# Moving the sum of two PSUM halves from POOL to DVE in an eight-core recommendation tower

### What does this kernel compute?

```python
for i in range(3):
    z = einsum('bmd,bnd->bmnd', x, hidden).reshape(B, -1, D)   # x: (512, 39, 32)
    cur = relu(einsum('bcd,co->bod', z, W[i]) + b[i][None, :, None])   # 200 outputs
    if i != 2:
        hidden, direct = cur[:, :100], cur[:, 100:]
    else:
        direct = cur
    finals.append(direct)
z = sum(concatenate(finals, axis=1), axis=-1)
h = relu(concatenate([z, dense_ctx], 1) @ W_top1 + b_top1)
h = relu(h @ W_top2 + b_top2)
y = h @ W_top3
```

### What was edited?

ACT copies the cross columns alone, into a buffer of half the size, and POOL's addition is gone. DVE adds the main columns to them, reading the main columns from PSUM; its addition stands in DVE's program behind the z_lo of the next pass's first unit, and waits for ACT's copy.

```diff
-        copied = sb(whole, "copied", [P, BLOCKS, 2 * MIX])
+        copied = sb(whole, "copied", [P, BLOCKS, MIX])
...
-            def add_cross(p):
-                pool.wait_ge(passes_copied, p + 1)
-                pool.tensor_tensor(copied[:, :, 0:MIX], copied[:, :, 0:MIX], copied[:, :, MIX:2 * MIX], ALU.add
-                                   ).then_inc(totals_made, 1)
...
             for p in range(LAST):
-                add_cross(p)
                 if GATHERED_FIRST + p < CHUNKS:
                     gather(GATHERED_FIRST + p)
...
-                columns = slice(0, MIX if p == LAST else 2 * MIX)
-                act.activation(copied[:, :, columns], mix[p % BANK_SLOTS][:, :, columns], ACT.Copy).then_inc(passes_copied, 1)
+                half = 0 if p == LAST else MIX
+                act.activation(copied[:], mix[p % BANK_SLOTS][:, :, half:half + MIX], ACT.Copy).then_inc(passes_copied, 1)
...
+            def add_main(p):
+
+                dve.wait_ge(passes_copied, p + 1)
+                dve.tensor_tensor(copied[:], mix[p % BANK_SLOTS][:, :, 0:MIX], copied[:], ALU.add
+                                  ).then_inc(totals_made, 1)
...
             for k in range(len(UNITS)):
                 if k + 1 < len(UNITS):
                     make_products(k + 1)
                 make_lo(k)
+                if ends_pass(k - 1):
+                    add_main(UNITS[k - 1][0])
                 if k in DVE_LO_BEHIND:
                     split_lo(W0_PIECES + DVE_LO_BEHIND[k])
```

### What does the profiler show before the change?

The page is one execution under the profiler, slowest core; times in us unless marked ns, Lnnn a source line. Parts: engine busy times, 40 slices in busy tenths (PEclk is TensorE's granted clock), DMA queues, the critical chain, the costliest instruction groups (busy, mean ns, idle before and its releaser), DMA issues.

```text
span 434.7 us, 6039 instructions; the slowest of 8 cores (422.8 to 434.7 us)
## 1 busy us (share of the span) xinstructions
PE 366.3 (84%) x2406; PEld 359.4 (83%) x2406; DVE 351.1 (81%) x195; ACT 226.7 (52%) x510; POOL 145.3 (33%) x99
## 2 busy tenths in 40 slices
PE   0087669579689898979877999999999999999992
PEld 0077659579689898979877999999999999999980
DVE  1253768879939999999993999999999999999710
ACT  1133446453443647465564465566766677676620
POOL 4777589981621412131254112020220202112000
PEclk9997887969969999999996999999999999999996
DMA  3776888961928383938370828398383744710000
GB/s 104 181 199 150 227 244 250 244 164 35 241 71 221 96 217 109 224 105 229 94 227 9 237 53 222 107 227 238 83 225 93 186 142 110 209 45 0 2 2 0
DMA packets 23941, 63.27 MB, mean 146 GB/s; under 512 B 7143, under 2 KB 12811, under 8 KB 23809
## 3 DMA queue, kind: packets, MB, share of 16 engines
q1 hardware_dynamic: 20995, 59.90, 52.0%
q10 hardware_dynamic: 2150, 2.67, 2.1%
q0 software_dynamic: 768, 0.32, 0.8%
HBM read 60.70 MB, written 2.17 MB: 145 GB/s over the span
## 4 chain that ended last, share of the span: by engine, by line
PE 56%; POOL 15%; DVE 15%; issue 6%; DMA 4%; ACT 1%; SPq 0%; DVEq 0%; ACTq 0%
PE mix L672 52%; DVE z L604 8%; DVE z_lo L610 6%; POOL activated L441 6%; POOL copied L427 5%; POOL gathered L417 4%; PE mix L690 2%; DMA factors<-x_rows 2%; DMA gathered<-table,table_rows 2%; DMA all_ids<-ids 1%; PE mix L720 1%; ACT copied L492 1%; POOL w_split L450 1%; POOL mixed L444 0%; ACT z_hi L484 0%
## 5 line engine op out<-in xcount | busy, mean ns | idle before, releaser
L672 PE MATMUL mix<-w_split,z_hi 126*128 126x400 f32 (+4 forms) x1166 | 233.7, 352 | 21.3 <-ACT z_hi L484 21.3
L672 PEld LDWEIGHTS mix<-w_split,z_hi 126*128 126x128 f32 (+2 forms) x1166 | 210.0, 198 | 21.7 <-issue 21.2
L604 DVE TENSOR_TENSOR z<-factors,other 126x1792 f32<-126x1792 f32 (+5 forms) x91 | 169.8, 1866 | 48.8 <-DMA factors<-x_rows 25.3
L484 ACT ACTIVATE z_hi<-z 126x1792 fp32r<-126x1792 f32 (+5 forms) x91 | 136.7, 1503 | 109.0 <-DVE z L604 109.0
L610 DVE TENSOR_TENSOR z_lo<-z,z_hi 126x1792 fp32r<-126x1792 f32 (+5 forms) x91 | 182.5, 2007 | 1.6 <-ACT z_hi L484 1.6
L672 PEld LDWEIGHTS mix<-w_split,z_lo 126*128 126x128 f32 (+2 forms) x1104 | 140.3, 197 | 18.2 <-DVE z_lo L610 18.1
L672 PE MATMUL mix<-w_split,z_lo 126*128 126x200 f32 (+2 forms) x1104 | 141.6, 279 | 15.1 <-DVE z_lo L610 15.0
L427 POOL TENSOR_TENSOR copied<-copied 128x400 f32<-128x400 f32 x23 | 58.8, 2554 | 221.6 <-ACT copied L492 221.5
L492 ACT ACTIVATE copied<-mix 128x800 f32<-128x800 f32 (+1 forms) x24 | 19.8, 825 | 57.4 <-PE mix L672 35.2
L529 ACT ACTIVATE mix<-mix,bias 100x32 f32<-100x32 f32 x176 | 45.2, 259 | 0.9 <-PE mix L690 0.6
L690 PE MATMUL mix<-ident,copied 128*100 128x128 f32 x96 | 17.2, 310 | 23.1 <-POOL copied L427 22.9
(11 more groups left out here) (20 smaller groups left out, 25.8 us busy)
## 6 DMA issues: line engine op xcount, KB each, us to landing
factors<-x_rows SPq DMA_DIRECT2D x16, 882.0 KB
factors<-x_rows SPq DMA_DIRECT2D x16, 756.0 KB
factors<-x_rows SPq DMA_DIRECT2D x16, 640.0 KB, 12.2
factors<-x_rows SPq DMA_DIRECT2D x6, 819.0 KB
other<-hidden_rows SPq DMA_DIRECT2D x16, 252.0 KB
other<-hidden_rows SPq DMA_DIRECT2D x16, 128.0 KB, 9.7
hidden_rows<-activated ACTq DMA_DIRECT2D x16, 100.0 KB
raw<-w SPq DMA_DIRECT2D x2, 689.1 KB
```

Source lines behind the costliest of these rows:

```text
L484: act.activation(z_hi[k % Z_SLOTS][area(k)], z[k % Z_SLOTS][area(k)], ACT.Copy).then_inc(hi_made, 1)
L604: dve.tensor_tensor(z[k % Z_SLOTS][rows, tiles], factors[slot][rows, i:i + tiles.stop], other[slot][rows, j, :].unsqueeze(1).to_broadcast( ...
L672: mm = pe.matmul(place[:, b, 0:(splits.stop - splits.start) * MIX], part[k % Z_SLOTS][rows, i, P * b:P * (b + 1)], w[layer][rows, first + ...
```

### What were the times without the change?

| | |
|---|---|
| time, median of 3 runs | 438.57 us (437.2 to 440.05) |
| the profiled execution's own time | 436.5 us |
| its span, slowest core (core 6) | 434.7 us |
| spans of the eight cores | 422.8 to 434.7 us |
| PE busy | 366.3 us (84%) |
| DVE busy | 351.1 us (81%) |
| ACT busy | 226.7 us (52%) |
| POOL busy | 145.3 us (33%) |

### Did it help?

Run time went down by 3.8%.

The changed kernel takes 421.92 us (median of 4 runs, 420.45 to 422.89) where the kernel before takes 439.31 us beside it: a ratio of 0.9621, 95% interval [0.9569, 0.9673]. The profiled execution took 421.82 us; its slowest core (core 1) spans 420.0 us, and the eight cores span 409.7 to 420.0 us. For the experiments the kernel before was run 13 times again, with a median of 438.93 us. The times given for the experiments are medians of all runs, while ratios and intervals leave out runs in a slower state of the chip; without those the medians are 438.2 us for the kernel before, 436.7 with layer 0 alone changed, 428.8 with DVE standing aside and 425.3 with DVE adding from SBUF.

What follows compares the result with a forecast made beforehand. PE was taken to set the pace from about 240 us on, with nothing to win there; earlier, 16 us from two layer 1 stands plus 4 us in layer 0 make 20 us, giving 418 us, range 410 to 427.

Steps and rivals of the forecast that it cites:

- Where the gain would come from: Before about 240 us, where PE stands at transpositions for POOL's addition, 22.9 us on the slowest core; gain 20 us.
- two stands in layer 1: PE's two 5.7 us waits at transpositions, early and late in layer 1; with slowed work behind, about 8 us each, 16 together.
- The cost on DVE: 23 additions of 0.62 us on DVE, offset by 0.85 us a pass of stretching gone; ACT's copy done by then.
- the 4 us counted for layer 0: Of 11.5 us of PE's transposition waits in layer 0, where DVE often awaits factor loads, 4 us count as real.
- The strongest way to the other side: DVE becomes the limit in layers 1 and 2; 14 us plus copy waits added, some 10 us gained: about 443 us.

Runs made afterwards that it cites:

- run 13: Not a label but part of "run 13 times again": the unchanged kernel before, repeated 13 times for the experiments, median 438.93 us.

### Why was the prediction right, and the step that missed?

The main cause: POOL's addition needs 1 to 1.6 us, but beside a DVE that works without a gap it took up to 8.8 us, and PE, whose program has the transposition next, stood for 5.1 to 5.7 us behind it, and then went on at half its clock for a while (granted clock 0.50 over 5 us on the slowest core). This happened 13 times on the eight cores of the profiled execution before, once or twice on each, always with an addition of layer 1. On DVE the addition took 0.56 to 0.57 us each time, and from the second pass on PE has no such wait left. With the change made in layer 1 alone the kernel took 421.21 us, with the whole change 421.92; the kernel before took 438.93 and 439.31 us beside them.

- **Where the gain would come from: right.** The prediction put 16 of its 20 us on two stands in layer 1 on the slowest core, 5.7 us each with about 2.3 us of lowered clock behind. The change in layer 1 alone gave 17.7 us by the medians, 14.6 us by the ratio of 0.9667 (3.33% of 438.93). In its trace the stretch from the transposition of pass 7 to that of pass 16 is 12.1 us shorter than before, as the mean of the cores; with 13 stands on 8 cores that is 7.5 us a stand, where 8 were forecast. PE's waits in that stretch fell by 10.0 us, so 2.1 us net are left for faster work, 1.3 us a stand in place of the 2.3 forecast for the clock. That the slowest core has two stands was read from a single execution; three of the other cores had one.
- **Why POOL was late: the prediction didn't say; the runs do.** With POOL's work left as it was and DVE made to wait in layer 1 until POOL had added, the additions lasted 1.05 to 1.65 us on the slowest core, the stands in layer 1 were gone, and the kernel took 429.5 us. DVE was silent at the end of every long addition because it waited for PE, and PE stood because of POOL. The Trainium skill, page "SBUF — State Buffer", section "SBUF: two separate sides", says that a DVE instruction with two SBUF inputs and a GpSimd (POOL) instruction that reads SBUF exclude each other, and that whichever starts first holds the other off until it is done. The trace agrees in one direction, where the DVE instruction beside POOL's addition grew from 1.75 to 2.60 us. In the other the measurement differs, and it decides: in the long cases, of up to 8.8 us, POOL's addition wasn't let in when the running instruction ended, but stayed out through four more.
- **The cost on DVE: right, save for the first pass.** 0.62 us an addition was forecast, 0.565 us was measured, and on the slowest core DVE's wait for ACT's copy came to 0.2 us in all; four other cores waited 4.4 to 9.3 us for it, once, at the first pass. DVE's busy time fell, from 351.1 to 348.9 us: the additions added 13.0 us, and z_lo, no longer stretched by POOL's addition, fell from 182.5 to 170.5 us and z from 169.8 to 168.9; the rest of the fall is overlap, which busy time counts once. In layer 2 a pass takes 18.6 us before and after.
- **The step that missed: the 4 us counted for layer 0.** "I count 4 us of them as real" isn't borne out: with the change in layer 0 alone the ratio was 0.9975 [0.9924, 1.0026], which is 1.1 us, and at most 3.3 by the interval, and the whole change was no faster than the change in layer 1 alone. Layer 0 itself does get faster, on the mean of the cores by 8.2 us at the transposition of pass 7 in the changed kernel. But PE then reaches a unit of layer 1 whose weights POOL hasn't split yet, behind its sums in the same queue. It waits 1.6 to 9.2 us for that on each core, 5.2 us on the mean, where before only one core had such a wait, of 0.4 us. One pass later 2.1 us are left. With layer 1 as it was, the lead went altogether: in the run with layer 0 alone changed there were 17 stands in place of 13, and 0.4 us were left at the end. Here is that wait in the changed kernel, POOL first and then PE, on the slowest core:

```profile
90.61 7.18 POOL L436 TENSOR_TENSOR activated<-activated 100x128 f32<-100x128 f32 x4
97.88 1.59 POOL L439 TENSOR_TENSOR mixed<-activated 100x8 f32<-100x8 f32 x1
99.43 2.70 POOL L445 TENSOR_TENSOR w_split<-raw,w_split 126x1200 fp32r<-126x1200 f32 x1
```

```profile
102.19 4.37 PE L674 MATMUL mix<-w_split,z_hi 126*128 126x400 f32 x12 [3.84 <-POOL w_split L445]
```

So the forecast gain of 20 us came out as 17.4 us by the medians, 14.4 to 18.9 by the interval. The shortfall of 2.6 us could be the layer 0 term, but no run measures it that closely. 421.92 us lies inside the range of 410 to 427 us. The strongest way to the other side, DVE becoming the limit at about 443 us, didn't happen: layer 2, where DVE is busy 96% of the time (280 to 373 us, slowest core), kept its 18.6 us a pass, and even with ACT's full copy and both operands in SBUF the kernel with the addition on DVE took 423.51 us.

Open: why POOL gets in when the running DVE instruction ends in most passes and is passed over four times in others. The moment at which it comes doesn't decide it: in the kernel before, 28 additions of layer 1 began 1.28 to 1.31 us into a z_lo of 2.01 us; 17 of them took 1.61 to 1.64 us and 11 took 8.79 to 8.83. Here is a short one of the slowest core, where POOL gets in behind the z_lo and the product beside it takes 2.87 us in place of 2.01:

```profile
200.03 2.01 DVE L610 TENSOR_TENSOR z_lo<-z,z_hi 126x1792 fp32r<-126x1792 f32 x1
201.31 1.64 POOL L427 TENSOR_TENSOR copied<-copied 128x400 f32<-128x400 f32 x1 [11.17 <-ACT copied L492]
201.96 2.87 DVE L604 TENSOR_TENSOR z<-factors,other 126x1792 f32<-126x1792 f32 x1
```

### What carries over to other kernels?

In this kernel an addition that PE waits for in program order was badly placed on POOL, beside a DVE that works without gaps. What gives such a case away is the spread of the durations (1.02 to 8.81 us on the slowest core), not their mean of 2.55 us. Moving the addition to the busy engine even lightened that engine, by 2.2 us of busy time, as POOL's additions had stretched DVE's instructions. And a wait is worth what lies behind it: with the change in layer 1 alone, PE kept 12.8 to 19.3 us of such waits in layer 0 on each core, and the kernel was as fast as with the whole change, where PE waited 1.6 to 9.2 us for one of POOL's splits of weights instead.

### What did the runs show of the hardware that was not expected?

- POOL's tensor_tensor of 400 elements takes 1.02 to 1.05 us undisturbed and up to 2.75 us when it has to let one DVE instruction end first. In the long cases of layers 1 and 2 it takes 8.0 to 8.8 us, ending 0.89 us after DVE falls silent.
- In the kernel after, POOL's splits of the weights for layer 2 take over the part of the one held up: 11.15 and 11.41 us on the slowest core, and 24.09 and 24.33 us on two cores when DVE adds from SBUF, against 2.31 to 4.20 us on the slowest core before. In the kernel after no one stands for them. The two of over 24 us did cost: the load of the next weights comes behind the split, ACT waited for that load, and PE stood 9.9 and 11.5 us for ACT. So the change takes the addition out of POOL's hold-up and leaves the hold-up itself; whether the changed kernel can lose as much to it isn't shown, its longest split took 15.0 us.
- The hold goes the other way too. DVE's z_lo grew from 2.02 to 4.63 us beside a split of 3.08 us in the run in which DVE stood aside.
- With one operand in PSUM, DVE's addition took 0.56 to 0.57 us in all passes on all eight cores. With both in SBUF it took 0.56 to 0.83 us, and 2.86 us once, beside a split of weights on POOL.
